# First row tile of the last GEMM split in the step before, low parts on VectorE, last tile read from PSUM

### What does this kernel compute?

```python
# x: (16, 128, 1024) float32
x = x + tanh(g_xattn[0]) * L0_xattn(layernorm(x), ctx)
x = x + tanh(g_ffn[0])   * L0_ffn(layernorm(x))
x = x + tanh(g_xattn[1]) * L1_xattn(layernorm(x), ctx)     # window of 16 keys, 8 heads
x = x + tanh(g_ffn[1])   * L1_ffn(layernorm(x))

def L1_ffn(input, weight, bias, centroids, assignments):
    x = input.reshape(-1, 1024)
    hits = softmax(x @ centroids.T / 0.1) > 0.01           # 64 clusters
    query_sel, cluster_sel = any(hits, axis=1), any(hits, axis=0)
    row_sel = cluster_sel[assignments]
    dense = x @ weight.T + bias                            # 1024 x 1024
    return where(query_sel[:, None] & row_sel[None, :], dense, 0)
```

### Which lines change?

The high part of row tile 0 is made by ScalarE one step sooner (9 instead of 10) and its low part by VectorE in step 9; the loads of rows 0 and 1 are asked for in step 7 instead of 8. For that, the tiles of the split rows are laid out by slot: slot 1's two parts lie where both high parts lay, and slot 0's two where both low parts lay. All low parts of the weights are made by VectorE, where every second one was GpSimd's. The halves of the last row tile are gated directly from PSUM, with no copy by ScalarE ahead of it.

```diff
@@ -1231,7 +1231,7 @@
             first_sb = scope(nc, under)[0]
             raw = first_sb("f1_raw", [P, NC, D]); qs = first_sb("a_qs", [P, 2, DPAD]); ks = first_sb("a_ks", [P, 2, 4, DPAD])
         f1_lo = sb("f1_lo", [P, NC, D], F32R)
-        f1_hi_t = sb("f1_xt_hi", [P, 2, NC, P], F32R)
+        odd_hi, odd_lo = sb("f1_xt_hi1", [P, NC, P], F32R), sb("f1_xt_lo1", [P, NC, P], F32R)
         f1_gap = sb("f1_gap", [P, 2 * DPAD - 2 * D])
         f1_hi = sb("f1_hi", [P, NC, D], F32R)
         raw_in = [sem(f"f1_raw_in{r}") for r in range(NC)]
@@ -1277,7 +1277,8 @@
         chance = sem("se_chance"); small = sem("se_small"); chosen = sem("se_chosen")
         fin = sem("se_fin"); fin_pe = sem("se_fin_pe")
         x3_out = [sem(f"se_x3_out{k}") for k in range(2)]; xt_out = [sem(f"se_xt_out{k}") for k in range(2)]
-        f1_lo_t = sb("f1_xt_lo", [P, 2, NC, P], F32R)
+        f1_hi_t = [sb("f1_xt_hi0", [P, NC, P], F32R), odd_hi]
+        f1_lo_t = [sb("f1_xt_lo0", [P, NC, P], F32R), odd_lo]
         flat = lambda a: a.rearrange("p a b -> p (a b)")
         area = lambda a, kinds, n: a[:].rearrange(f"p {kinds} -> p ({kinds})")[:, 0:n]
         rows4 = lambda a, n: a.rearrange("p (r d) -> p r d", r=n)
@@ -1288,7 +1289,7 @@
         f1_out = x2
         bias_in = sem("f1_bias_in"); masked = sem("f1_masked")
         f1_x_in = [sem(f"f1_x_in{k}") for k in range(4)]; r_in = [sem(f"f1_r_in{k}") for k in range(2)]
-        whi = sem("f1_whi"); wlo = [sem(f"f1_wlo{k}") for k in range(2)]; xhi = sem("f1_xhi"); xlo = sem("f1_xlo"); mm = sem("f1_mm")
+        whi = sem("f1_whi"); wlo = sem("f1_wlo"); xhi = sem("f1_xhi"); xlo = sem("f1_xlo"); mm = sem("f1_mm")
         copied = sem("f1_copied"); based = sem("f1_based"); gated = sem("f1_gated"); f1_sum = sem("f1_summed")
         out_sem = [sem(f"f1_out{k}") for k in range(2)]
         block = ctx.enter_context(nc.Block())
@@ -1391,7 +1392,7 @@
                     sp.dma_start(e.out[t][:, part], f1_out[:, s % 2, part]).then_inc(out_sem[s % 2], 16)
 
             def ending(s):
-                if s == 8:
+                if s == 7:
                     sp.wait_ge(v_ready, 2 * B + START)
                     for k in range(2):
                         sp.wait_ge(xt_out[k], 16 * (B // 2 - 2) + START)
@@ -1466,13 +1467,7 @@
                 pool.wait_ge(scaled, done(2 * t + 1))
                 pool.tensor_tensor(nmr[:, col], negm[:, col], rstd[:, col], ALU.mult).then_inc(root, 1)
 
-            def weights_lo(s):
-                if 9 <= s <= 12:
-                    r = 2 * s - 17
-                    pool.wait_ge(whi, r + 1)
-                    pool.tensor_tensor(f1_lo[:, r, :], raw[:, r, :], f1_hi[:, r, :].bitcast(F32), ALU.subtract).then_inc(wlo[1], 1)
-
-            staggered(pool, N, PER, [(11, shift), (11, values), (4, each(residual)), (3, each(deviation)), (None, weights_lo)])
+            staggered(pool, N, PER, [(11, shift), (11, values), (4, each(residual)), (3, each(deviation))])
 
         @block.vector
         def _(dve):
@@ -1554,12 +1549,12 @@
 
             def weights_lo(r):
                 dve.wait_ge(whi, r + 1)
-                dve.tensor_tensor(f1_lo[:, r, :], raw[:, r, :], f1_hi[:, r, :].bitcast(F32), ALU.subtract).then_inc(wlo[0], 1)
+                dve.tensor_tensor(f1_lo[:, r, :], raw[:, r, :], f1_hi[:, r, :].bitcast(F32), ALU.subtract).then_inc(wlo, 1)
 
             def rows_lo(t, s, i):
                 dve.wait_ge(xhi, t + 1)
                 dve.wait_ge(mm, 2 * t - 2 + START)
-                dve.tensor_tensor(flat(f1_lo_t[:, s % 2]), f1_rows[:, s % 2, :], flat(f1_hi_t[:, s % 2]).bitcast(F32),
+                dve.tensor_tensor(flat(f1_lo_t[s % 2][:]), f1_rows[:, s % 2, :], flat(f1_hi_t[s % 2][:]).bitcast(F32),
                                   ALU.subtract).then_inc(xlo, 1)
 
             def base(t, s, i):
@@ -1571,6 +1566,15 @@
                 k = s % 2
                 dve.wait_ge(based, t + 1)
                 dve.wait_ge(out_sem[k], 32 * (2 * i + s // 2) + START)
+                if isinstance(t, int) and t == B - 1:
+                    for h in range(2):
+                        part = slice(h * 512, h * 512 + 512)
+                        dve.wait_ge(mm, done(2 * t + h))
+                        dve.scalar_tensor_tensor(f1_out[:, k, part], s_bank[:, h, :], gate(t), row_mask[:, part],
+                                                 ALU.mult, ALU.mult).then_inc(gated, 1)
+                        dve.wait_ge(gated, done(2 * t + h))
+                        dve.tensor_tensor(f1_out[:, k, part], f1_out[:, k, part], f1_xin[:, s, part], ALU.add).then_inc(f1_sum, 1)
+                    return
                 for h in range(2):
                     part = slice(h * 512, h * 512 + 512)
                     dve.wait_ge(copied, 2 * t + h + 1 + START)
@@ -1582,10 +1586,11 @@
                     dve.tensor_tensor(f1_out[:, k, part], f1_out[:, k, part], f1_xin[:, s, part], ALU.add).then_inc(f1_sum, 1)
 
             def ending(s):
-                if s == 10:
+                if s == 9:
                     rows_lo(0, 0, 0)
                 if 9 <= s <= 12:
                     weights_lo(2 * s - 18)
+                    weights_lo(2 * s - 17)
                 if s == 13:
                     rows_lo(1, 1, 0)
                 if s == 16:
@@ -1663,7 +1668,7 @@
             def rows_hi(t, s, i):
                 act.wait_ge(r_in[s % 2], 16 * (2 * i + s // 2 + 1))
                 act.wait_ge(mm, 2 * t - 2 + START)
-                act.activation(flat(f1_hi_t[:, s % 2]), f1_rows[:, s % 2, :], ACT.Copy).then_inc(xhi, 1)
+                act.activation(flat(f1_hi_t[s % 2][:]), f1_rows[:, s % 2, :], ACT.Copy).then_inc(xhi, 1)
 
             def copy_out(t, s, h):
                 part = slice(h * 512, h * 512 + 512)
@@ -1687,8 +1692,6 @@
                     act.wait_ge(scored, done(N - 1))
                     for r in range(NC):
                         act.wait_ge(raw_in[r], 16)
-                if s == 10:
-                    rows_hi(0, 0, 0)
                 if 9 <= s <= 12:
                     weights_hi(2 * s - 18)
                     weights_hi(2 * s - 17)
@@ -1708,10 +1711,16 @@
                 rows_hi(u + HEAD, s, i + 1)
 
             def copies(u, s, i):
+                if isinstance(u, int) and u + HEAD == B - 1:
+                    return
                 for h in range(2):
                     copy_out(u + HEAD, s, h)
 
-            staggered(act, N, PER, [(None, ending_open), (10, exponential), (2, each(normalise)), (1, each(rows_out)),
+            def first_rows(s):
+                if s == 9:
+                    rows_hi(0, 0, 0)
+
+            staggered(act, N, PER, [(None, ending_open), (10, exponential), (None, first_rows), (2, each(normalise)), (1, each(rows_out)),
                                     (0, each(chances)), (9, turn_out), (5, attention_out), (4, each(projected)),
                                     (8, value_out), (None, ending)])
             staggered(act, B - HEAD, 4, [(1, next_rows), (0, copies)], started=(next_rows,))
@@ -1807,7 +1816,7 @@
 
             def chunk(t, s, h, c):
                 for x, w in ((f1_hi_t, f1_hi), (f1_hi_t, f1_lo), (f1_lo_t, f1_hi)):
-                    m = pe.matmul(s_bank[:, h, :], x[:, s % 2, c, :], w[:, c, h * 512:(h + 1) * 512],
+                    m = pe.matmul(s_bank[:, h, :], x[s % 2][:, c, :], w[:, c, h * 512:(h + 1) * 512],
                                   start=c == 0 and w is f1_hi and x is f1_hi_t, stop=c == NC - 1 and x is f1_lo_t)
                 if c == NC - 1:
                     m.then_inc(mm, 1)
@@ -1827,7 +1836,7 @@
                 if j == 0:
                     pe.wait_ge(added, done(N - 1))
                     pe.wait_ge(xlo, done(0))
-                pe.wait_ge(wlo[j % 2], j // 2 + 1)
+                pe.wait_ge(wlo, j + 1)
                 for h in range(2):
                     chunk(0, 0, h, j)
```

### Where does the old version spend its time?

One profiled execution on the slowest core, in us unless ns is written; L12 is line 12 of the kernel. 1 busy time (PEld: TensorE's weight loads), 2 busy tenths in 40 slices (PEclk: granted clock), 3 DMA queues, 4 the chain that ended last, 5 costly groups with the idle time before them and its releaser, 6 DMA issues. The chain is left out here.

```text
span 2082.0 us, 50425 instructions
## 1 busy us (share of the span) xinstructions
PE 1962.0 (94%) x20126; PEld 1588.2 (76%) x20126; DVE 1062.4 (51%) x1856; ACT 674.6 (32%) x1146; POOL 397.5 (19%) x352
## 2 busy tenths in 40 slices
PE   7999899999995999999999899999699998989998
PEld 7999889999994777777777477777467676767787
DVE  5444331121112555555555465554688787873445
ACT  2222221111100344434444211111267565673211
POOL 0000000000004311101110200000466565652000
PEclk9999999999996999999999999999799999999999
DMA  5332345343238545544552445554754443522443
GB/s 197 122 121 101 144 143 187 129 141 120 99 140 330 188 175 199 223 183 163 212 218 77 158 152 184 186 184 152 210 173 147 132 143 120 152 99 97 142 138 135
DMA packets 149435, 328.71 MB, mean 158 GB/s; under 512 B 56432, under 2 KB 82672, under 8 KB 141104
## 3 DMA queue, kind: packets, MB, share of 16 engines
q1 hardware_dynamic: 147344, 326.04, 43.6%
q10 hardware_dynamic: 1952, 0.60, 0.1%
HBM read 200.25 MB, written 125.83 MB: 157 GB/s over the span
## 5 line engine op out<-in xcount | busy, mean ns | idle before, releaser
L1119 ACT ACTIVATE a_pt<-a_st_bank 128x1024 f32<-128x1024 f32 x128 | 131.2, 1025 | 268.8 <-PE a_st_bank L1165 268.8
L1452 POOL TENSOR_TENSOR a_sm<-a_sm,a_nmax 113x1024 f32<-113x1024 f32 x84 | 159.6, 1908 | 92.8 <-DVE a_nmax L1511 92.8
L1065 DVE TENSOR_REDUCE a_nmax<-a_s_bank 128x8 f32<-128x1024 f32 x128 | 156.6, 1224 | 21.3 <-PE a_s_bank L1153 14.9
L212 PE MATMUL q_qb<-q_xt_hi,wq_hi 128*128 128x256 f32 x512 | 146.3, 286 | 2.8 <-DVE wq_lo L154 2.8
L212 PE MATMUL kv_banks<-kv_ct_hi,wk_hi 128*128 128x256 f32 x512 | 145.5, 284 | 2.9 <-DVE wk_lo L154 2.9
L212 PE MATMUL q_qb<-q_xt_lo,wq_hi 128*128 128x256 f32 x512 | 145.5, 284 | 0.0
L212 PE MATMUL q_qb<-q_xt_hi,wq_lo 128*128 128x256 f32 x512 | 145.5, 284 | 0.0
L212 PE MATMUL kv_banks<-kv_ct_lo,wk_hi 128*128 128x256 f32 x512 | 144.9, 283 | 0.0
L212 PE MATMUL kv_banks<-kv_ct_hi,wk_lo 128*128 128x256 f32 x512 | 144.9, 283 | 0.0
L1737 PE MATMUL a_s_bank<-a_ks,a_qs 64*49 64x256 f32 x1344 | 96.9, 403 | 31.1 <-issue 11.0
L1505 DVE TENSOR_TENSOR a_sm<-a_s_bank,a_band 113x1024 f32<-113x1024 f32 x84 | 102.7, 1223 | 27.4 <-PE a_s_bank L1737 25.6
(11 more groups left out here) (214 smaller groups left out, 4657.0 us busy)
## 6 DMA issues: line engine op xcount, KB each, us to landing
a_qs<-q SPq DMA_DIRECT2D x32, 1024.0 KB, 5.2
a_ks<-k SPq DMA_DIRECT2D x32, 1024.0 KB, 7.1
k<-raw SPq DMA_DIRECT2D x32, 512.0 KB, 4.6
a_vraw<-v SPq DMA_DIRECT2D x32, 304.0 KB
q_xin<-in_x SPq DMA_DIRECT2D x16, 512.0 KB, 6.0
q<-q_out_lo SPq DMA_DIRECT2D x16, 512.0 KB, 4.1
q<-q_out_hi SPq DMA_DIRECT2D x16, 512.0 KB, 4.8
kv_cin<-in_ctxT SPq DMA_DIRECT2D x8, 1024.0 KB, 5.7
```

The source lines that it names most:

```text
L212: m = pe.matmul(out, a(x, c), b(y, c), start=(i + j == 0), stop=(len(terms) * j + i == n - 1))
L1065: dve.tensor_reduce(to, s_bank[:].rearrange("p b (h x) -> p b h x", h=4), X, ALU.max, negate=True).then_inc(maxed, 1)
L1119: act.activation(pt[:, s % 2], st_bank[:].rearrange("p b (h x) -> p (b h) x", h=4), ACT.Exp).then_inc(expd, 1)
L1452: pool.tensor_tensor(sm[live, k], sm[live, k], nmax[live, k, :].unsqueeze(2).to_broadcast([LIVE, 16, KEYS]), ALU.add).then_inc(shifted, 1)
```

### What were the times without the change?

| what | value |
|---|---|
| time, median of 3 runs (lowest, highest) | 2078.23 us (2074.82, 2081.5) |
| profiled execution, its own time | 2083.73 us |
| span of the profile | 2082.0 us |
| TensorE (PE) busy | 1962.0 us, 94% |
| VectorE (DVE) busy | 1062.4 us, 51% |
| ScalarE (ACT) busy | 674.6 us, 32% |
| GpSimd (POOL) busy | 397.5 us, 19% |

### What happened to the run time?

Run time stayed within half a per cent, down by 0.32%.

Over 20 runs each, the kernel after took 2074.81 us (median; 2068.69 to 2081.47) and the kernel before 2081.63 us (2074.82 to 2086.2). The ratio is 0.9968, with a 95% interval from 0.9959 to 0.9978: 6.7 us less (0.0032 x 2081.63), with bounds of 4.6 and 8.5 us. The profiled execution after has a span of 2074.7 us, against 2082.0.

The account below looks back on a forecast made before the run. TensorE was taken to bound the kernel where the change acts. The terms 2.0 + 2.7 + 2.4 + 1.1 - 1.2 + 0.6 = 7.6 us led to 2070.5 us, 0.37% less, with a range of 2066 to 2077.

Parts of the forecast that it names:

- The first hole: TensorE idle 3.50 us until row tile 0's low part is there; 2.0 us of idle time counted as won.
- The low clock behind it: The 12 matmuls after the wait for row tile 0's low part, 5.46 us against 2.80; 2.7 us counted as won.
- the two clock terms: Low-clock gains: 2.7 us after the wait for row tile 0's low part, 1.1 us after that for the last weights.
- The second hole: TensorE's 2.38 us wait for GpSimd's last low part of the weights; 2.4 us idle and 1.1 us low clock go.
- three holes: Idle stretches of TensorE ahead of the low/high product that the change can touch; 3.50 and 2.38 us are given.
- the normalised rows: At the last weights, TensorE will then wait for these rows, which do not come sooner; about 1.2 us taken off.
- The end: After the last matmuls, ScalarE's copy of 0.61 us falls out of the chain; 0.6 us won.
- The way to a slower kernel: VectorE's 3 x 1.22 us and ScalarE's earlier split delay the last logits' reduction, exponentials and copies: 2085 us; slower, chance 0.05.

### Why was the prediction right, and which of its terms were off?

The forecast was 2070.5 us, 7.7 us less than the 2078.23 us known then, with a range of 2066 to 2077 us. Measured were 2074.81 us and a ratio of 0.9968: 6.7 us less than the kernel before, whose median over 20 runs was 2081.63 us. Direction and size hold. That the sum came so near to the time is in part luck: in the traces the same places give 8.9 us and not 7.6, as the start, the four matmuls behind its first 12 and the end give more than was counted, and the time shows 2.2 us less than the traces.

**The main cause of the measured gain is the earlier split of the first row tile.** The whole change gives 6.7 us. With all of it but the earlier split the kernel was only 1.9 us faster than before (ratio 0.9991, interval 0.9978 to 1.0003), which leaves 4.8 us to the split (between 1.5 and 8.1 us by an estimate from the two intervals). With the split alone the trace shows TensorE entering the last GEMM 10.91 us after the attention's last mask, as in the whole change and not 13.57 us as before, and 5.46 us less up to the long run of 606 matmuls that ends the GEMM; its time, 0.9988 (0.9971 to 1.0004), is too uncertain to show the gain by itself. All low parts on VectorE with nothing else gave no measurable difference (1.0001, 0.9987 to 1.0015).

- The first hole. The forecast took 2.0 us of the 3.5 us in which TensorE waited for the rows' low part, with the first unit at about 1869.5 us. It starts with no wait, 10.91 us behind the mask, 2.66 us sooner. It does not start sooner still because ScalarE's split now stands ahead of its copy for the logits: TensorE waits 0.6 us for that copy, and its 16 matmuls behind the wait take 0.3 us longer.
- The low clock behind it. Before, the granted clock of the window from 1872 to 1880 us was 0.62, and 12 matmuls took 5.46 us; after, it was 1.00 and they took 2.80 us. Of the two levels, 1.2 and 2.4 GHz, TensorE was at the lower one while it did that work. The forecast's 2.7 us are in the trace, **but the time of another kernel speaks against counting such a term in full.** With both idle holes of the kernel before filled with useless transposes, the trace had the full clock everywhere the forecast had counted a loss and was 4.45 us shorter there, but the kernel took 0.9996 of the time of before (0.9985 to 1.0006). There the two clock terms, 2.7 and 1.1 us, together with the 0.4 us of the matmuls behind the first, were worth at most 3.1 us, and perhaps nothing. Whether they were worth less than forecast in the whole change as well is not shown: its interval, 4.6 to 8.5 us, holds the 7.6 us of the sum.
- The second hole. The forecast took 2.4 us of idle time and 1.1 us of low clock here. The 2.38 us until GpSimd's last low part went, and so did 0.57 us ahead of an earlier one; the forecast spoke of three holes and priced two. It took back 1.2 us for the normalised rows. TensorE waits 1.5 us for them, and 1.2 us more for the low part of row tile 1, which stands behind them on ScalarE and VectorE: this new wait was not foreseen. In all the forecast had 2.3 us for this place. The traces have 2.0 us: the 7.74 us won from the mask to the 606 matmuls, less the 2.66 of the start, the 2.66 of its matmuls and the 0.41 of the four behind them.
- The end. The forecast took 0.6 us, ScalarE's copy. **This term was too small.** From the last matmul to the end of the last addition it took 2.62 us before and 1.50 us after, 1.12 us less, in the whole change and with the last tile's edit alone. The forecast left out that the new code also adds the first half of the last tile ahead of the second half's gating, so that one addition of 0.69 us stands behind the last matmul and not two.
- The way to a slower kernel, three subtractions of 1.22 us ahead of the logits' reduction. Part of it is real: without the earlier split, one subtraction more there delays the first unit by 1.0 us. With the split it costs nothing: the first unit starts 10.91 us behind the mask with the third subtraction and without it.

Two subtractions in a row took 2.36 us on VectorE where GpSimd stood idle, but the first one of weight row 4 took 2.27 us beside GpSimd's addition of the residual (2.41 us). It had taken as long in the kernel before, whose timeline shows the two:

```profile
1882.73 2.39 POOL L1458 TENSOR_TENSOR se_x<-se_x 128x1024 f32<-128x1024 f32 x1 [7.59 <-ACT se_x L1640]
1883.95 2.26 DVE L1557 TENSOR_TENSOR f_lo<-f_raw,f_hi 128x1024 fp32r<-128x1024 f32 x1 [1.40 <-ACT f_hi L1661]
```

The Trainium skill, in SBUF — State Buffer, section "SBUF: two separate sides", states that a VectorE operation with two inputs in SBUF and a GpSimd operation that reads SBUF exclude each other for a whole instruction. Both traces agree: the subtraction ends some 1.1 us behind the addition. Taking over GpSimd's subtractions thus costs VectorE little here: its two for the last four weight rows took 2.26 and 2.39 us, each beside an operation of GpSimd, and its four now take 3.40 and 2.35 us by pairs.

What stays open is where the gain of the stretches at full clock went in the time. Among 46 executions of the kernel before, the 14 with a mean granted clock of 0.975 took 2079.9 us on average; at the same mean clock five of the whole change took 2075.2 us and five of the kernel with both holes filled 2081.3 us. Three with the split alone took 2077.8 us, and four with all of the change but the split 2081.0 us. So at equal clock the whole change gives about 4.7 us and the split alone about 2, while the rest without the split and the fillers give none. For the whole change that is near what its trace no longer waits, 3.0 us of TensorE's idle time and 1.12 us at the end; the fillers take no wait away. These are few runs, and the mean clock is known to 0.001 only, some 2 us. Whether the low clock behind the holes is missing in many executions anyway, or comes elsewhere instead, was not told apart.

### What carries over to other kernels?

Look at what an engine waits for where two stages meet, and ask whether the last operand waits for memory and not for data: here the high part of the split rows lay over the attention's queries, and another place for row tile 0 let its split run a step sooner. Count idle time that goes, but take the slow matmuls behind it as an upper bound until a run with the hole filled by useless work has shown that the time follows the trace: here 4.45 us of them in a trace were worth between nothing and 3.1 us in the time. At the end of a kernel, look at the timeline and not at the chain of waits alone, which named one of two additions here. A change of several parts is best checked both ways, each part alone and the whole without it, since parts of 1 to 5 us in 2080 are hardly resolved alone.

### What did the runs show that was not expected?

- The low clock behind an idle hole is not fixed. Behind the same 3.5 us hole, 12 matmuls took 5.46 us in the kernel before and 4.58 us in the one whose only change is at the end; behind a 2.38 us hole the 6 matmuls took 2.49, 2.93, 2.54 and 1.66 us in four traces. Behind the two waits of 1.5 and 1.2 us, the 12 matmuls took 3.06 us in the whole change and 4.62 and 4.60 us in the two kernels without the earlier split. The Trainium skill says in TensorE: Matmul & The Clock Gate, section "What's actually happening", that the number of slow matmuls varies from run to run of one kernel. The traces agree, and one trace's loss is a poor price.
- The spread between executions goes with the clock. Of the 20 runs of the kernel after, the fastest took 2068.69 us at a mean granted clock of 0.978 and the slowest 2081.47 us at 0.972: 12.8 us for 0.006, almost twice the change itself.
- An earlier request did not make an earlier load. The whole change asks for the rows one step sooner, and they are still loaded 0.19 us after the mask's start, as before. So the gain of the split comes from its earlier place in ScalarE's and VectorE's order of work and not from earlier data.
